# Routed-expert tiles on one Trainium2 core: the copies of the first expert weights go from the vector engine to the scalar engine

## The chip, the core and the metric

The kernel runs on one core of one Trainium2 chip. A core has a matrix engine (TensorE, PE in the rows; its weight loads are listed as PEld), a vector engine (VectorE, DVE), a scalar engine (ScalarE, ACT), a general engine (GpSimd, POOL), and SyncE (SP), which here only issues DMA transfers. The engines run their own instruction streams in order and meet at semaphores. SBUF is the on-chip memory, PSUM the banks into which the matrix engine writes. The metric is device microseconds (us) of one execution; lower is better.

## The reference

A graph attention layer is followed by a layer of routed experts, over 16 graphs of 512 tokens with 128 features.

```python
def _L0_gnn_ref(feat, adj, ...):                 # feat is layernorm(x)
    h = feat @ W
    logits = swap(h @ a_1) + h @ a_2 + (h @ a_12) @ swap(h)
    attention = softmax(where(adj > 0, leaky_relu(logits), NEG_INF))
    return elu(feat @ W_1 + (attention @ feat) @ W_2)

def _L0_ffn_ref(x, gate_w, gate_b, w1, b1, w2, b2, gamma, beta):   # E = 16 experts, K = 2 per token
    topk_vals, topk_idx = top_k(x @ gate_w + gate_b, 2)
    h = relu(einsum('bsh,ehf->bsef', x, w1) + b1)                  # 128 -> 256
    expert_out = einsum('bsef,efh->bseh', h, w2) + b2              # 256 -> 128
    y = x + sum(softmax(topk_vals) * expert_out[topk_idx])
    return layernorm(y) * gamma + beta

x = x + _L0_gnn_ref(layernorm(x), adj, ...)
x = x + _L0_ffn_ref(layernorm(x), ...)
```

The kernel computes only the two experts that each token picks.

## The kernel before

**Two stages.** In the first stage (the function `turns` and the bodies it calls, to about 255 us) the 16 graphs go through the attention. Each token's row is then written twice, once for each of its experts, into bins in DRAM: GpSimd issues 8 indirect transfers per graph (`scatter_row`, line 581, `expert_bins<-row_out,slots` in the rows). The places in the bins come from `slot(g)` on the vector engine, and the 8 transfers of graph g wait for it. The bins are cut into tiles of 128 rows that all belong to one expert. There are NT = 158 tiles, 95 for the graphs 0 to 9 and 63 for the graphs 10 to 15, worked in batches of BT = 4.

**Tile stage, one batch of four tiles.** SyncE loads the token rows (`load_tokens`). The matrix engine transposes them (`tokens_transposes`, line 990), and the scalar engine copies the result out of PSUM (`tokens_copy`, line 776, `xgT<-bank`). The matrix engine multiplies by the first expert weights (`first`, line 1003), and the scalar engine makes the hidden values (`hidden_relu`, line 785, `hidT<-bank,b_cols`, four instructions per pair of tiles). The matrix engine multiplies by the second weights (`second`, lines 1016 and 1018). The vector engine takes each tile's result out of PSUM and adds it to the token row (`out_of`, line 1368, `y<-bank,xg`), and SyncE stores it in DRAM. In step b the matrix engine's order is `first(b)`, `tokens_transposes(b + 2)`, `second(b - 1)`.

**The first weights.** All experts' first weights lie in SBUF in `w1_all`. Which expert a tile has is known only at run time, and each tile's 128x256 block is copied into a ring of WS = 12 places, `w1_cur`, before `first` uses it. Before the change all copies are made by the vector engine (`weights_copy`, line 1337, `w_cur<-w_all` in the rows): 4 in the body of the last graph, 8 behind it, and from there the batch b + 3 at the head of batch b. Each is a `tensor_tensor` maximum of the block with itself, so both of its inputs are in SBUF.

**The end of a graph.** When the results of all tiles of a graph are stored, GpSimd gathers them back: `gather_results(g)`, line 634, `yy<-expert_results,slots`, 8 indirect transfers per graph, 128 in all, all behind the last scatter on GpSimd's queue. The n-th gather (from 0) needs tile 22 + n for the graphs 0 to 9 (n up to 79), and tile 37 + n, at most tile 157, for the graphs 10 to 15, since the tiles of the second group of graphs begin at 95 and their first graph is complete only with tile 117. The vector engine then makes sums and statistics of graph g (`final_stats`, `final_variance`, `variance_eps`, lines 1374 to 1389) behind tile 50 + 17g/2, centres behind the next tile (`centre`, line 1396) and finishes the graph five tiles behind the statistics (`final_newton`, `final_sum`, lines 1414 to 1421 and 1405). The scalar engine takes the root in between (`final_root_of`, line 793), in the batch of tile 57 + 17g/2. For g below 14 this is woven into the tiles; graph 15 ends the kernel (`last_stats`, `last_sum`).

Of the kernel before, what the change touches and what calls it, by code (L numbers as in the profile page):

```python
# [19 lines left out]
def graph_attention_and_routed_experts(nc, x, adj, W, a_1, a_2, a_12, W_1, W_2, gate_w, gate_b, w1, b1, w2, b2,  # L20
# [45 lines left out]
    with ExitStack() as ctx:  # L66
# [144 lines left out]
        s_mm1, s_hr = sem("hidden_done"), sem("hidden_relu_made")  # L211
        s_w1 = sem("expert_w1_copied")
        s_mm2, s_y = sem("expert_out_done"), sem("expert_out_made")
# [208 lines left out]
        def sums_of(g):  # L422

            return acc[:, g % AB, :]

        LATE = 5
        SPLIT_AT = 9
# [215 lines left out]
        def _(act):  # L643
# [135 lines left out]
            def hidden_relu(p):  # L779
# [8 lines left out]
                for t in (2 * p, 2 * p + 1):  # L788
                    experts.ahead(pos(t))

            def final_root_of(g):
                act.wait_ge(s_fvar, g + 1)
                nc.scalar.activation(final_root[:, g % VB, :], final_var[:, g % VB, :], ACT.Sqrt).then_inc(s_root, 1)  # L793
# [19 lines left out]
            for b in range(1, BATCHES):  # L813
                for p in pairs(b):
                    hidden_relu(p)
                if b + 2 < BATCHES:
                    tokens_copy(b + 2)
                if b == 1:
                    rows_copy(g - 1)
# [17 lines left out]
        def _(pe):  # L837
# [155 lines left out]
            def first(b):  # L993

                pe.wait_ge(s_xgt, b + 1)
                for p in pairs(b):
                    if p < 4:
                        pe.wait_ge(*graph_reads[hidden_bank(p)])
                    wait_for(pe, s_hr, p - 3)
                    pe.wait_ge(s_w1, 2 * p + 2)  # L1000
                    for t in (2 * p, 2 * p + 1):
                        for c in range(FC):
                            m1 = mm(hidden_of(t, c), w1_cur[:, t % WS, c * P:(c + 1) * P], xgT[:, t % NB, :], start=True,  # L1003
                                    stop=True)
                    m1.then_inc(s_mm1, 1)
# [57 lines left out]
        def _(dve):  # L1063
# [268 lines left out]
            def weights_copy(t):  # L1332

                e = experts.of(pos(t))
                wait_for(dve, s_mm1, (t - WS) // 2 + 1)
                w = w1_all[:, bass.ds(e, 1), :].rearrange("p a f -> p (a f)")
                V.tensor_tensor(w1_cur[:, t % WS, :], w, w, ALU.max).then_inc(s_w1, 1)  # L1337

            def weights_copies(b):

                for t in batch(b):
                    weights_copy(t)
                    experts.ahead(pos(t))

# [93 lines left out]
            for t in range(NT):  # L1438
                b = t // BT
                if t % BT == 0:  # L1440
                    weights_copies(b + 3)
                out_of(t)
# [92 lines left out]
```

## Time and profile before

| | us |
|---|---|
| median of 3 runs | 500.15 |
| lowest and highest | 499.99 and 501.38 |
| the profiled execution, its time | 500.19 |
| its span in the profile | 498.4 |
| first stage | 0 to about 255 |
| tile stage, first matmul with expert weights to the last result | 255.7 to 465.8 |
| what is left of gathers and final statistics | 465.8 to 498.4 |

The profile gives busy time and idle time per engine, the chain of work that ended last, and a timeline. For a stage with five engines at work the share of busy time does not say what bounds it; the start-to-start distances of the instructions of an engine do, together with the idle time in front of them and its releaser. A GpSimd row of an indirect transfer is the time in which the engine makes the transfer's descriptors, not the time of the data.

### The profile page before, as it was taken

Reading aid. Unit: us, or ns where it says so; the run is one execution under the profiler, and the core shown is the slowest. Engines: PE = TensorE matmul, PEld = TensorE weight load, DVE = VectorE, ACT = ScalarE, POOL = GpSimd, SP = SyncE. Lnnn points to the kernel's source line nnn. Section 1 sums busy time; section 2 is a strip of 40 time slices with the busy share of each in tenths; the row PEclk is TensorE's granted clock in tenths of the full one; section 3 lists DMA queues with packets and bytes.
Section 4 is the critical chain, followed back from the end, with each engine's and each line's share of the span. In section 5 each row is a group of like instructions: output and inputs, shape, how many; then the busy total and the mean of one; then the engine's idle time right before and its main releaser. Section 6 shows DMA issues by size and latency. Waiting matters only on the chain.

```text
span 498.4 us, 11551 instructions
## 1 busy us (share of the span) xinstructions
PE 427.9 (86%) x3197; PEld 364.4 (73%) x3197; DVE 408.4 (82%) x1800; ACT 319.2 (64%) x859; POOL 336.8 (68%) x336
## 2 busy tenths in 40 slices
PE   3789999999999999989989899999999999896000
PEld 3357778777777777768688799999999899896000
DVE  5334799999999989998798788889989999897654
ACT  3578888898878898878746465656564664452000
POOL 2121238878877887866586768877877877787772
PEclk9989999999999999999989899999999999999555
DMA  8633574974554646317300446666666766555422
GB/s 250 200 117 113 198 204 179 312 231 146 171 148 162 230 145 218 134 52 252 97 29 32 124 135 166 170 146 177 171 180 186 195 182 167 160 154 153 106 74 63
DMA packets 82275, 78.84 MB, mean 158 GB/s; under 512 B 7795, under 2 KB 67619, under 8 KB 80934
## 3 DMA queue, kind: packets, MB, share of 16 engines
q1 hardware_dynamic: 73446, 60.99, 41.2%
q0 software_dynamic: 8192, 16.86, 11.5%
q8 instruction: 28, 0.46, 0.4%
q10 hardware_dynamic: 576, 0.26, 0.2%
q14 instruction: 33, 0.27, 0.2%
HBM read 44.44 MB, written 33.65 MB: 157 GB/s over the span
## 4 chain that ended last, share of the span: by engine, by line
DVE 49%; PE 27%; issue 10%; POOL 4%; ACT 4%; DMA 4%; DVEq 1%; POOLq 0%; ACTq 0%; SPq 0%
PE bank L1018 9%; PE bank L1003 8%; DVE bn L1079 5%; POOL yy L634 4%; DVE prob L1095 4%; DMA yy<-expert_results,slots 3%; DVE y L1368 3%; DVE no_edge L1073 3%; DVE w_cur L1337 3%; DVE row_out L1137 2%; DVE z L1108 2%; DVE x_sb L1120 2%; DVE mv L1084 2%; DVE top_no L1250 2%; DVE acc L1396 2%
## 5 line engine op out<-in xcount | busy, mean ns | idle before, releaser
L581 POOL DMA_INDIRECT expert_bins<-row_out,slots x128 | 144.2, 1126 | 39.9 <-issue 32.2
L634 POOL DMA_INDIRECT yy<-expert_results,slots x128 | 140.4, 1097 | 39.0 <-issue 31.1
L785 ACT ACTIVATE hidT<-bank,b_cols 128x128 f32<-128x128 f32 x316 | 86.4, 383 | 49.7 <-PE bank L1003 40.5
L1018 PE MATMUL bank<-w_sb,hidT 128*128 x632 | 94.2, 292 | 0.0
L1018 PEld LDWEIGHTS bank<-w_sb,hidT 128*128 128x128 f32 x632 | 84.6, 195 | 2.3
L1003 PE MATMUL bank<-xgT,w_cur 128*128 128x128 f32 x632 | 79.2, 279 | 4.4 <-issue 2.2
L1003 PEld LDWEIGHTS bank<-xgT,w_cur 128*128 128x128 f32 x632 | 75.1, 195 | 5.4 <-issue 4.5
L879 PEld LDWEIGHTS bank<-vh,probT 128*128 128x128 f32 x512 | 63.2, 192 | 15.1 <-issue 13.9
L871 PE MATMUL bank<-featT,qT 128*128 128x512 f32 x128 | 67.1, 607 | 0.0
L879 PE MATMUL bank<-vh,probT 128*128 128x128 f32 x512 | 65.5, 276 | 0.7 <-ACT probT L666 0.7
L1095 DVE CUSTOM_DVE_ANT_0 prob<-bank,relu 128x512 f32<-128x512 f32 x64 | 42.7, 680 | 25.4 <-ACT relu L671 25.3
L675 ACT ACTIVATE prob<-prob,row_min 128x512 f32<-128x512 f32 x64 | 46.1, 720 | 21.6 <-DVE row_min L1095 21.6
L1337 DVE TENSOR_TENSOR w_cur<-w_all 128x256 f32 x158 | 56.4, 416 | 2.9 <-issue 2.6
L567 POOL TENSOR_SCALAR var_eps<-mv 128x4 f32<-128x4 f32 x32 | 8.7, 271 | 69.1 <-DVE mv L1084 68.8
L1368 DVE SCALAR_TENSOR_TENSOR y<-bank,xg 128x128 f32<-128x128 f32 x158 | 47.1, 342 | 8.2 <-PE bank L1018 8.1
L572 POOL TENSOR_TENSOR rstd<-var_eps,half 128x4 f32<-128x4 f32 x32 | 48.3, 1509 | 4.5 <-ACT feat L716 1.9
L793 ACT ACTIVATE final_root<-final_var 128x4 f32<-128x4 f32 x16 | 3.3, 208 | 66.1 <-DVE final_var L1389 66.1
L671 ACT ACTIVATE relu<-bank 128x512 f32<-128x512 f32 x64 | 37.8, 591 | 10.0 <-PE bank L871 7.8
L666 ACT COPY probT<-bank 128x512 f32<-128x512 f32 x64 | 35.9, 585 | 5.1 <-PE bank L861 5.1
L1016 PE MATMUL bank<-b_sum,ones_bf 96*128 x158 | 35.4, 224 | 3.8 <-DVE y L1368 3.7
L861 PEld LDWEIGHTS bank<-ident,prob 128*128 128x128 f32 x256 | 30.6, 145 | 9.7 <-issue 8.2
L861 PE MATMUL bank<-ident,prob 128*128 128x128 f32 x256 | 36.5, 275 | 0.1
(143 smaller groups left out, 758.6 us busy)
## 6 DMA issues: line engine op xcount, KB each, us to landing
adj_sb<-in_adj_dram SPq DMA_DIRECT2D x16, 1024.0 KB, 6.2
expert_bins<-xg SPq DMA_DIRECT2D x10, 1032.0 KB, 9.4
expert_results<-y SPq DMA_DIRECT2D x78, 128.0 KB
xg<-expert_bins SPq DMA_DIRECT2D x38, 258.0 KB, 3.7
x_sb<-in_x_dram SPq DMA_DIRECT2D x16, 256.0 KB, 7.4
out_dram<-x_sb SPq DMA_DIRECT2D x15, 256.0 KB
expert_bins<-row_out,slots POOLq DMA_INDIRECT x128
w_all<-in_L_ffn_w_dram SPq DMA_DIRECT2D x1, 2048.0 KB, 13.7
```

Of the source, the lines that this page charges most:

```text
L572: nc.gpsimd.tensor_tensor(rstd[:, o:o + TPG], var_eps[:, o:o + TPG], half[:, o:o + TPG], ALU.pow).then_inc(done, 1)
L581: nc.gpsimd.indirect_dma_start(bins[u], bass.IndirectOffsetOnAxis(ap=slots[:, g, i, j:j + 1], axis=0), row_out[:, r, j, i, :], None).then_ ...
L634: nc.gpsimd.indirect_dma_start(yy[:, b, i, j * D:(j + 1) * D], None, results[0:rows, :], bass.IndirectOffsetOnAxis(ap=slots[:, g, i, j:j + 1],
L785: r = nc.scalar.activation(hidT[:, t % NB, c * P:(c + 1) * P], hidden_of(t, c), ACT.Relu, bias=b1_cols[:, bass.ds(e * FC + c, 1)])
L861: last = nc.tensor.transpose(bank[2 + i % 2][:, c * P:(c + 1) * P], prob[:, i, c * P:(c + 1) * P], ident[:, :])
L871: mm(bank[i % 2][:, :], qT[:, b, i * P:(i + 1) * P], featT[:, b, :], start=False, stop=True).then_inc(s_s, 1)
L879: last = mm(bank[6][:, i * P:(i + 1) * P], probT[:, i, c * P:(c + 1) * P], vh[:, b, c, 0:D], start=(c == 0), stop=(c == TPG - 1))
L1003: m1 = mm(hidden_of(t, c), w1_cur[:, t % WS, c * P:(c + 1) * P], xgT[:, t % NB, :], start=True, stop=True)
L1018: m2 = mm(out_psum(t), hidT[:, t % NB, c * P:(c + 1) * P], w2_sb[:, bass.ds((e * FC + c) * D, D)], start=False, stop=(c == FC - 1))
L1095: V.tensor_tensor_reduce(prob[:, i, :], bank[i % 2][:, :], relu4[:, i % 2, :], -ALPHA, 3e38, ALU.add, ALU.min, row_min[:, i:i + 1]).then_i ...
L1337: V.tensor_tensor(w1_cur[:, t % WS, :], w, w, ALU.max).then_inc(s_w1, 1)
L1368: V.scalar_tensor_tensor(out=y[:, y_slot(t), :], in0=out_psum(t), scalar=xg[:, v, D:D + 1], in1=xg[:, v, 0:D], op0=ALU.mult, op1=ALU.add). ...
```

## The change

The scalar engine gets a `weights_copies(b)` of its own and calls it for batch b + 2 behind `tokens_copy(b + 2)`, in every batch from 1 on, so for the tiles 12 to 157. It counts on a semaphore of its own, `s_w1_late`, for which the matrix engine waits from tile 12 on. The vector engine keeps the tiles 0 to 11, whose copies are now `tensor_copy` with one input and without the wait for `s_mm1`, and its 146 other copies go, with the loads of expert numbers that belonged to them (`experts.ahead`).

```diff
+        s_w1, s_w1_late = sem("expert_w1_copied"), sem("expert_w1_copied_late")
...
+        DVE_COPIES = 3 * BT
...
+            def weights_copies(b):
+                for t in batch(b):
+                    e = experts.of(pos(t))
+                    act.wait_ge(s_mm1, (t - WS) // 2 + 1)
+                    nc.scalar.copy(w1_cur[:, t % WS, :],
+                                   w1_all[:, bass.ds(e, 1), :].rearrange("p a f -> p (a f)")).then_inc(s_w1_late, 1)
...
                 if b + 2 < BATCHES:
                     tokens_copy(b + 2)
+                    weights_copies(b + 2)
...
-                    pe.wait_ge(s_w1, 2 * p + 2)
+                    if p < DVE_COPIES // 2:
+                        pe.wait_ge(s_w1, 2 * p + 2)
+                    else:
+                        pe.wait_ge(s_w1_late, 2 * p + 2 - DVE_COPIES)
...
             def weights_copy(t):
                 e = experts.of(pos(t))
-                wait_for(dve, s_mm1, (t - WS) // 2 + 1)
-                w = w1_all[:, bass.ds(e, 1), :].rearrange("p a f -> p (a f)")
-                V.tensor_tensor(w1_cur[:, t % WS, :], w, w, ALU.max).then_inc(s_w1, 1)
+                V.tensor_copy(w1_cur[:, t % WS, :], w1_all[:, bass.ds(e, 1), :].rearrange("p a f -> p (a f)")).then_inc(s_w1, 1)
...
                 for t in batch(b):
                     weights_copy(t)
-                    experts.ahead(pos(t))
...
             for t in range(NT):
-                b = t // BT
-                if t % BT == 0:
-                    weights_copies(b + 3)
                 out_of(t)
```

On the vector engine, around the final statistics of graph 0, in the middle of the tile stage, the order before is this (an ISA row sets the address of the expert; `w_cur<-w_all` is a copy of first weights):

```order
L1374 TENSOR_TENSOR acc<-yy 128x512
L1378 BN_STATS bn<-acc 128x6 x4
L1384 BN_AGGR final_mv<-bn 128x2 x4
L1389 TENSOR_SCALAR final_var<-final_mv 128x4
L1368 SCALAR_TENSOR_TENSOR y<-bank,xg 128x128
L1396 SCALAR_TENSOR_TENSOR acc<-acc,final_mv,gamma_all 128x128 x4
L1337 ISA
L1337 TENSOR_TENSOR w_cur<-w_all 128x256
...
L1368 SCALAR_TENSOR_TENSOR y<-bank,xg 128x128 x4
L1414 RECIPROCAL final_rstd<-final_root 128x4
```

and with the change:

```order
L1383 TENSOR_TENSOR acc<-yy 128x512
L1387 BN_STATS bn<-acc 128x6 x4
L1393 BN_AGGR final_mv<-bn 128x2 x4
L1398 TENSOR_SCALAR final_var<-final_mv 128x4
L1377 SCALAR_TENSOR_TENSOR y<-bank,xg 128x128
L1405 SCALAR_TENSOR_TENSOR acc<-acc,final_mv,gamma_all 128x128 x4
L1377 SCALAR_TENSOR_TENSOR y<-bank,xg 128x128 x4
L1423 RECIPROCAL final_rstd<-final_root 128x4
```

The four copies between the centring and the next four results have gone; nothing else moved.

On the scalar engine, at the root of graph 0, the order before is this:

```order
L785 ACTIVATE hidT<-bank,b_cols 128x128
L776 COPY xgT<-bank 128x512
L793 ACTIVATE final_root<-final_var 128x4
L785 ISA
```

and with the change:

```order
L786 ACTIVATE hidT<-bank,b_cols 128x128
L777 COPY xgT<-bank 128x512
L796 ISA
L796 COPY w_cur<-w_all 128x256
...
L801 ACTIVATE final_root<-final_var 128x4
L786 ISA
```

Four copies now stand between the copy of the tokens and the root, and the root, which waits for the vector engine, stands ahead of the next batch's hidden values and copies.

## Rows read from the trace of the kernel before

**Rows 1.** Page: busy time by engine, and the group of gathers.
```profile
PE 427.9 (86%) x3197; PEld 364.4 (73%) x3197; DVE 408.4 (82%) x1800; ACT 319.2 (64%) x859; POOL 336.8 (68%) x336
...
L634 POOL DMA_INDIRECT yy<-expert_results,slots x128 | 140.4, 1097 | 39.0 <-issue 31.1
```

**Rows 2.** The chain that ended last, its last transfer: start us, us, what.
```profile
489.23 2.42 DMA yy<-expert_results,slots
```

**Rows 3.** Timeline of POOL: start us, us, engine, line, operation [idle before <-releaser].
```profile
274.21 1.10 POOL L581 DMA_INDIRECT expert_bins<-row_out,slots  x1 [0.20 <-issue]
...
297.29 1.01 POOL L581 DMA_INDIRECT expert_bins<-row_out,slots  x1 [1.80 <-DVE slots L1307]
...
311.06 0.99 POOL L634 DMA_INDIRECT yy<-expert_results,slots  x1 [0.30 <-issue]
...
425.45 1.30 POOL L634 DMA_INDIRECT yy<-expert_results,slots  x1 [0.31 <-issue]
```

**Rows 4.** Timeline of DVE and POOL where copies and indirect transfers meet.
```profile
255.53 2.76 DVE L1337 TENSOR_TENSOR w_cur<-w_all 128x256 f32 x8
255.61 3.51 POOL L581 DMA_INDIRECT expert_bins<-row_out,slots  x1 [0.30 <-issue]
...
317.43 1.42 DVE L1337 TENSOR_TENSOR w_cur<-w_all 128x256 f32 x4
317.51 2.15 POOL L634 DMA_INDIRECT yy<-expert_results,slots  x1 [0.30 <-issue]
319.96 0.94 POOL L634 DMA_INDIRECT yy<-expert_results,slots  x1 [0.30 <-issue]
```

**Rows 5.** Stretches: busy us (x instructions) by engine, PEclk, DMA share, GB/s.
```profile
320.00:355.00 35.00, 35.00 (x315) 34.60 (x314) 31.77 (x111) 21.20 (x74) 27.69 (x25) 1.00 0.64 161
355.00:459.00 104.00, 95.86 (x831) 92.17 (x830) 96.25 (x383) 55.64 (x195) 81.69 (x74) 1.00 0.64 172
468.00:490.20 22.20, 0.00 (x0) 0.00 (x0) 10.71 (x47) 0.41 (x2) 17.04 (x17) 0.50 0.32 86
```

**Rows 6.** The chain, one batch of the tile stage: start us, us, what.
```profile
319.60 1.79 PE bank L1003 x16
...
324.06 1.89 PE bank L1003 x16
```

**Rows 7.** Timeline of DVE through one graph's final statistics.
```profile
354.65 0.68 DVE L1374 TENSOR_TENSOR acc<-yy 128x512 f32<-128x512 f32 x1
...
356.81 1.43 DVE L1337 TENSOR_TENSOR w_cur<-w_all 128x256 f32 x4
358.16 0.34 DVE L1368 SCALAR_TENSOR_TENSOR y<-bank,xg 128x128 f32<-128x128 f32 x1
...
359.46 0.86 DVE L1368 SCALAR_TENSOR_TENSOR y<-bank,xg 128x128 f32<-128x128 f32 x3
...
361.84 0.17 DVE L1414 RECIPROCAL final_rstd<-final_root 128x4 f32<-128x4 f32 x1
...
363.69 0.86 DVE L1368 SCALAR_TENSOR_TENSOR y<-bank,xg 128x128 f32<-128x128 f32 x3
```

**Rows 8.** Timeline of ACT in the tile stage.
```profile
320.63 2.17 ACT L785 ACTIVATE hidT<-bank,b_cols 128x128 f32<-128x128 f32 x8 [0.74 <-PE bank L1003]
322.64 0.63 ACT L776 COPY xgT<-bank 128x512 f32<-128x512 f32 x1
...
381.69 0.64 ACT L776 COPY xgT<-bank 128x512 f32<-128x512 f32 x1
382.15 2.24 ACT L785 ACTIVATE hidT<-bank,b_cols 128x128 f32<-128x128 f32 x8
```

**Rows 9.** Groups of ACT: the copy from SBUF to SBUF, busy us, mean ns.
```profile
L709 ACT COPY row_out<-row_out 128x512 f32<-128x512 f32 x16 | 9.6, 602 | 0.0
```

**Rows 10.** Who waited for whom: us in total, times, longest us.
```profile
ACT final_root L793 <- DVE final_var L1389: 66.1, 15, 10.0
...
PE bank L910 <- DVE slots L1307: 2.4, 1, 2.4
```

More of the change, by code:

```diff
@@ L211, in graph_attention_and_routed_experts @@
         s_mm1, s_hr = sem("hidden_done"), sem("hidden_relu_made")
-        s_w1 = sem("expert_w1_copied")
+        s_w1, s_w1_late = sem("expert_w1_copied"), sem("expert_w1_copied_late")
         s_mm2, s_y = sem("expert_out_done"), sem("expert_out_made")
```

## The prediction

> **What bounds the kernel now.** I read the end of the chain first, then the engine found there, then what that engine waits for, and only then the busy shares.
>
> The chain ends in the last gathered transfer. It starts at 489.23 and lands 2.42 us later [rows 2], and behind it there is only the last graph's arithmetic, 498.4 - 489.23 = 9.2 us to the end of the span. So the end is set by when GpSimd issues its last gather. The busy shares don't say so: GpSimd has 68%, PE 86% and the vector engine 82% [rows 1]. They leave out the 0.30 us between two indirect transfers, and so would hide that GpSimd has a full queue. From 274.21 to 489.23 it issues 24 scatters and 128 gathers, one behind the other [rows 3]. The one real wait is 1.80 us for the places of graph 15 [rows 3]. All other gaps are 0.20 to 0.31 us.
>
> A free gather takes 0.94 + 0.30 = 1.25 us [rows 4]. The real pace is slower: from 311.06 to 425.45 80 gathers, 1.43 us each; from there to 489.23 47 gathers, 1.36 us each; over all 178.2 / 127 = 1.40 us. In the last stretch, where no weights are copied, 17 gathers are busy 17.04 us, so 1.00 + 0.30 = 1.31 us [rows 5]. What the long ones have in common is shown by the timelines laid beside each other. A gather that begins at 317.51, just behind the start of four weight copies (317.43, 1.42 us), takes 2.15 us. A scatter that begins at 255.61 in eight copies (255.53, 2.76 us) takes 3.51 us. Each is the free time plus what was left of the copies, within 0.15 us [rows 4]. So GpSimd is held while the vector engine makes these copies.
>
> Beside this runs the tile work. From 320 to 355 PE is busy in 35.00 of 35.00 us [rows 5], and one batch takes 324.06 - 319.60 = 4.46 us [rows 6]: PE bounds the batches there. From 355 to 459 PE is busy in 95.86 of 104.00 us and the vector engine in 96.25 [rows 5]. There the vector engine bounds them. One graph's final work costs it 2.16 us (354.65 to 356.81), then 1.04 for the centring (358.16 to 359.46, less one result of 0.26), then 1.85 (361.84 to 363.69): 5.05 us per 8.5 tiles. A tile costs it a copy, 1.35 / 4 = 0.34 us, and a result, 0.26 us [rows 7]. That makes 8.5 x 0.60 + 5.05 = 10.1 us, against 8.5 x 4.46 / 4 = 9.5 us on PE.
>
> **The change, part by part.** I walk from where the two kernels part.
>
> The twelve copies that stay. They cost between nothing and today's 0.34 us each [rows 7]. They lie at 253 to 258, and graph 15's way to its last scatter goes over the scalar engine there. I take nothing for them, and 0.3 us for the four copies that are no longer in the way at 272: the series of 24 scatters starts at 273.9.
>
> GpSimd loses its holds. A transfer then costs between 1.25 us and the 1.31 us of the last stretch, which still has the sums of a graph (0.68 us with two SBUF inputs) in its way. I take 1.28 for the 24 scatters and 1.30 for the gathers, nearer to 1.31. By that the first gather starts at 273.9 + 24 x 1.28 = 304.6. The places of graph 15 must be there when scatter 17 is due, 273.9 + 20.5 = 294.4. They come at 297.3 today, and PE stood 2.4 us for the places of graph 14 [rows 10], which the vector engine made behind two batches of copies, 2.7 us. I take 2.5 us off: 294.8, a wait of 0.4 us. The first gather is at 305.0 in place of 311.06.
>
> The tiles must keep up with that. Without copies the vector engine has 8.5 x 0.26 + 5.05 = 7.3 us of work in 9.5, so PE bounds all batches, at 4.46 us. The weights at 319.60 [rows 6] are those of batch 11. Tile 117 is in batch 29, whose results leave PE when the weights of batch 31 begin: 319.60 + 20 x 4.46 = 408.8, less 2.0 us for the earlier places, plus 0.9 us for the results: 407.7. Its store takes about as long as the transfer in rows 2, some 2.6 us: 410.3. Gather 80 is the first that needs tile 117. GpSimd would be ready for it at 305.0 + 80 x 1.30 = 409.0. So it waits 1.3 us, and from here the time hangs on the tiles as much as on GpSimd.
>
> From gather 80 on GpSimd is the slower one again, 8 x 1.30 = 10.4 us per graph against 9.5. Last gather: 410.3 + 47 x 1.30 = 471.4. End of the span: 471.4 + 9.2 = 480.6. The profiled execution took 500.19 - 498.4 = 1.8 us more than its span, and is within 0.1 us of the median of 500.15. That gives 482.4, so **482 us**, 3.6% less.
>
> What the scalar engine takes on. Eight hidden-value instructions follow each other in 322.64 - 320.63 = 2.01 us, a copy of 512 columns in 382.15 - 381.69 = 0.46 us [rows 8]. The before trace has no copy of 256 columns from SBUF between other work. Lower bound: the 0.25 us spacing of 128 columns. Upper: the 0.60 us that a 512-column copy from SBUF takes on its own [rows 9]. I take 0.33, between the two spacings by width, since the instructions overlap in rows 8. A batch then costs 2.01 + 0.46 + 4 x 0.33 = 3.8 us of 4.46: hidden by PE, with 0.15 us per copy to spare. At 0.60 it costs 4.9, 0.4 us more than PE, over some 28 batches to tile 117: 12 us, 494. The copies are due one batch and a half after the scalar engine begins a batch: it begins 0.9 + 0.3 us into `first(b)`, half of its 1.79 us [rows 6] and the way to the engine, and ends at about 5.0; `first(b + 2)` begins at 8.9, so 3.9 us of slack. The added wait for `s_mm1` was met a batch earlier and holds nothing.
>
> Behind them stands the root. The scalar engine stood 66.1 us, 15 times, at most 10.0, for the vector engine's variance [rows 10]. So far that delayed hidden values only; now the copies of the next batch stand behind it. With the vector engine in step with PE I expect 1 to 2 us at a root before tile 117, inside the 3.9.
>
> On the holds, the Trainium skill, "SBUF — State Buffer", section "Who interferes with whom", says that a vector instruction with two SBUF inputs contends with a GpSimd instruction that reads SBUF; by that rule the trace agrees with its 3.51 us. The same section infers that `tensor_tensor` does not stall descriptor generation, because that needs the write interface only; by that sentence the long gathers would have another cause and would stay, which is the first rival. It also says that a plain fp32 copy locks GpSimd out in a 2-port mode; that would concern the twelve copies at 253 to 258 only.
>
> **The rivals.**
>
> *The holds are not the copies'.* GpSimd keeps its 1.40 us. Then only its waits shrink: first gather at 311.06 - 1.8 - 0.3 = 309.0, last at 309.0 + 127 x 1.40 = 486.8, time 486.8 + 9.2 + 1.8 = 498, 0.4% less, whatever PE gains. For it: rows 4 hold only two pairs, and the data transfers of the stage could lengthen a transfer's making too. Against it: the two pairs agree in length and in place.
>
> *The scalar engine becomes the bound.* From 0.48 us per copy on, or where loads of expert numbers stand in its queue: 486 to 494. Against it: the overlap in rows 8.
>
> *Slower: the root blocks the copies.* Each root that the scalar engine waits for longer than the slack of 3.9 us makes PE late by the rest, at each of the 8 roots of graphs 0 to 7 before tile 117. To pass 501.6 the tiles must lose 19.6 us, so 2.5 us per root: it decides from waits of 6.4 us on. For it: 66.1 / 15 = 4.4 us on average and 10.0 at most today. Against it: those come from a late vector engine and from the gathers behind tile 157. At 7 us each: 482 + 8 x 3.1 = 507.
>
> *The change does less than it says*, because PE doesn't reach 4.46 us with all engines full: at 4.6, 28 x 0.14 = 4 us more, 486. That is in the range of the forecast.
>
> **How the numbers follow.** Forecast (477 to 487, from 1.25 to 1.33 us per gather and 4.46 to 4.6 us per batch) 0.70. Scalar engine as bound, 0.12. Holds not from the copies, 0.11, half of it within 0.3% and half under. Slower by the root, 0.07. The range for 8 in 10 goes from 476 to 491: it leaves out the last two and a part of the second. A measurement of this kernel tells about 0.3% from no change. Faster by more: 0.70 + 0.12 + 0.05 = 0.87; within: 0.06; slower: 0.07.
>
> **What would show it.** In the profile after: no gather above 1.5 us; gathers at a mean of 1.00 us busy in place of 1.097; first gather at about 305, gather 80 with a wait of a few us for a result or its store, last at about 471; PE busy without gaps to tile 157 at about 450, batches at 4.46 us; the vector engine at 75 to 80% from 355 on; the scalar engine at 80 to 90%, copies 0.3 to 0.4 us apart. Wrong would be: gathers still of 2 us (first rival), PE waiting for `w_cur` from the scalar engine (second), root waits above 4 us before tile 117 (third).

## The result, and the profile after

The changed kernel takes 483.65 us (median of 10 runs, 481.0 to 484.7), the one before, measured beside it, 499.93 us (median of 10). The ratio is 0.966, with a 95% interval of 0.9636 to 0.9685: 3.4% less, where 482 us were forecast. The profiled execution took 485.02 us with a span of 483.2, so it lies 1.4 us above the median. In the last set of runs below one of the six executions of after took 635.85 us, at a mean granted clock of 0.656 where the other five had 0.960 or 0.961; it is left out of the figures.

Page of after, busy time by engine and two groups (line, engine, operation, count | busy us, mean ns | idle before and its releaser):

```profile
PE 424.8 (88%) x3197; PEld 363.3 (75%) x3197; DVE 359.6 (74%) x1654; ACT 362.5 (75%) x1005; POOL 317.6 (66%) x336
...
L635 POOL DMA_INDIRECT yy<-expert_results,slots x128 | 126.8, 991 | 41.4 <-issue 29.6
...
L796 ACT COPY w_cur<-w_all 128x256 f32 x146 | 50.8, 473 | 0.0
```

Against [rows 1] the vector engine is 48.8 us less busy and the scalar engine 43.3 us more; TensorE's work is the same. The gather's mean fell from 1097 to 991 ns, although nothing was changed on GpSimd. Below, after is the changed kernel and before the one before it.

Timeline of POOL in after, the rows that answer to [rows 3], with the last gather of [rows 2] (start us, us, engine, line, operation [idle before <-releaser]):

```profile
274.87 1.10 POOL L582 DMA_INDIRECT expert_bins<-row_out,slots  x1 [0.20 <-issue]
...
296.42 0.96 POOL L582 DMA_INDIRECT expert_bins<-row_out,slots  x1 [1.35 <-DVE slots L1319]
...
307.25 1.30 POOL L635 DMA_INDIRECT yy<-expert_results,slots  x1 [0.50 <-DVE y L1377]
...
409.53 1.22 POOL L635 DMA_INDIRECT yy<-expert_results,slots  x1 [0.30 <-DVE y L1377]
413.27 0.95 POOL L635 DMA_INDIRECT yy<-expert_results,slots  x1 [2.52 <-DVE y L1377]
...
474.05 0.95 POOL L635 DMA_INDIRECT yy<-expert_results,slots  x1 [0.30 <-issue]
```

Three things are to be seen. The first gather starts 3.8 us earlier than before. The 79 gathers from 307.25 to 409.53 are (409.53 - 307.25) / 79 = 1.295 us apart, the 47 from 413.27 to 474.05 1.293 us, where before they were 1.43 and 1.36. And gather 80 (413.27) now stands 2.52 us for a result, where before [rows 3] it followed its neighbour without a wait: from there on the time hangs on tile 117, which ended at 409.1 (416.7 before). The last gather is 15.2 us earlier, and the 9.2 us behind it are the same.

Stretches of after (busy us (x instructions) of PE, PEld, DVE, ACT, POOL, then PEclk, DMA share, GB/s), to lay beside [rows 5]:

```profile
320.00:355.00 35.00, 35.00 (x315) 34.54 (x314) 23.90 (x92) 29.67 (x103) 26.76 (x28) 1.00 0.71 184
355.00:450.00 95.00, 93.19 (x831) 91.57 (x829) 72.49 (x309) 78.88 (x274) 70.83 (x73) 1.00 0.70 186
```

TensorE does its 831 instructions of the second stretch in 95 us where it took 104, and the vector engine has fallen from 93% to 76% there. The chain of after, one row per batch's first products, has them 4.46 us apart nearly all through:

```profile
363.86 1.79 PE bank L1015 x16
368.32 1.79 PE bank L1015 x16
```

What the scalar engine has taken on is seen in its timeline of after:

```profile
326.57 0.64 ACT L777 COPY xgT<-bank 128x512 f32<-128x512 f32 x1
327.04 1.39 ACT L796 COPY w_cur<-w_all 128x256 f32 x4
329.01 2.18 ACT L786 ACTIVATE hidT<-bank,b_cols 128x128 f32<-128x128 f32 x8 [0.59 <-PE bank L1015]
```

Four copies stand in 1.39 us, the last one's own duration included; their starts are 0.306 us apart (331.496, 331.802, 332.109, 332.415 one batch on). Then the engine stands 0.59 us for TensorE: it isn't the bound. Nor are the roots. Who waited for whom in after (us in total, times, longest us):

```profile
DVE y L1377 <- PE bank L1030: 43.6, 32, 2.9
ACT final_root L801 <- DVE final_var L1398: 36.0, 7, 10.1
...
ACT hidT L786 <- PE bank L1015: 19.9, 21, 4.9
```

The vector engine now waits for TensorE. The root's 66.1 us [rows 10] are 36.0, and of these only 2.1 us (375.3) and 1.1 us (384.2) fall before tile 117.

One more thing has changed, early in the tile stage. TensorE waits there for the places of graph 14 [rows 10]. These are its timeline at that wait and the stretch from the first products of batch 3 to those of batch 4 (columns as in the stretches above), before:

```profile
282.20 0.86 PE L910 MATMUL bank<-ident,row_out 128*128 128x128 f32 x4 [2.40 <-DVE slots L1307]
...
277.33:287.34 10.01, 7.61 (x58) 7.17 (x55) 7.01 (x32) 3.23 (x10) 7.88 (x8) 0.83 0.34 102
```

and after:

```profile
282.04 0.63 PE L919 MATMUL bank<-ident,row_out 128*128 128x128 f32 x4 [1.04 <-DVE slots L1319]
...
278.53:286.68 8.15, 6.41 (x58) 5.82 (x55) 4.83 (x25) 5.30 (x17) 6.04 (x7) 1.00 0.43 126
```

Before, TensorE stood for 2.40 us, and from 282.5 to 285.9 its granted clock was 0.50 (1.2 GHz): the same four transposes took 0.86 us in place of 0.63. In after it stood for 1.04 us and kept the clock of 1.00 (2.4 GHz). By the two together the batch is 1.9 us shorter, although a stop of 0.70 us ahead of the router's products (285.77) has come in.

### The profile page after: what moved, and what is told of

It is laid out like the page before. It is cut to its first block, busy times and chain, and to the rows that moved or that the text cites. A ratio compares the mean times of both kernels' runs of the same rounds, so it can differ in the third digit from the quotient of the medians.

```text
span 483.2 us, 11524 instructions
## 1 busy us (share of the span) xinstructions
PE 424.8 (88%) x3197; PEld 363.3 (75%) x3197; DVE 359.6 (74%) x1654; ACT 362.5 (75%) x1005; POOL 317.6 (66%) x336
## 4 chain that ended last, share of the span: by engine, by line
PE 43%; DVE 38%; issue 8%; ACT 4%; POOL 3%; DMA 1%; DVEq 1%; ACTq 1%; POOLq 0%; SPq 0%
PE bank L1030 15%; PE bank L1015 14%; DVE bn L1091 5%; DVE prob L1107 4%; POOL yy L635 3%; DVE no_edge L1085 3%; PE bank L999 3%; DVE row_out L1149 2%; DVE z L1120 2%; DVE x_sb L1132 2%; PE bank L880 2%; DVE mv L1096 2%; DVE top_no L1262 2%; PE bank L1028 2%; DVE x_sb L1128 2%
## 5 line engine op out<-in xcount | busy, mean ns | idle before, releaser
L582 POOL DMA_INDIRECT expert_bins<-row_out,slots x128 | 138.3, 1081 | 39.3 <-issue 32.5
L635 POOL DMA_INDIRECT yy<-expert_results,slots x128 | 126.8, 991 | 41.4 <-issue 29.6
L1030 PE MATMUL bank<-w_sb,hidT 128*128 x632 | 92.5, 288 | 0.0
L1030 PEld LDWEIGHTS bank<-w_sb,hidT 128*128 128x128 f32 x632 | 83.4, 192 | 2.0
L796 ACT COPY w_cur<-w_all 128x256 f32 x146 | 50.8, 473 | 0.0
```

Of the source, the lines that this page charges most:

```text
L582: nc.gpsimd.indirect_dma_start(bins[u], bass.IndirectOffsetOnAxis(ap=slots[:, g, i, j:j + 1], axis=0), row_out[:, r, j, i, :], None).then_ ...
L635: nc.gpsimd.indirect_dma_start(yy[:, b, i, j * D:(j + 1) * D], None, results[0:rows, :], bass.IndirectOffsetOnAxis(ap=slots[:, g, i, j:j + 1],
L796: nc.scalar.copy(w1_cur[:, t % WS, :], w1_all[:, bass.ds(e, 1), :].rearrange("p a f -> p (a f)")).then_inc(s_w1_late, 1)
L1030: m2 = mm(out_psum(t), hidT[:, t % NB, c * P:(c + 1) * P], w2_sb[:, bass.ds((e * FC + c) * D, D)], start=False, stop=(c == FC - 1))
```

## The experiments

Theory A: GpSimd stands still while the vector engine makes these copies. Theory B: only the vector engine's time counts. The first five kernels set the two apart. They ran in several sets, each with the kernel before in it, whose median was 499.66 to 500.18 us; so medians of two sets can be laid beside each other to about half a microsecond.

### Same engine, same time, one input

```
-                V.tensor_tensor(w1_cur[:, t % WS, :], w, w, ALU.max).then_inc(s_w1, 1)
+                V.tensor_reduce(w1_cur[:, t % WS, :], w.rearrange("p (f o) -> p f o", o=1), AX_X, ALU.add).then_inc(s_w1, 1)
```

> The kernel before, with its 158 copies of first weights on the vector engine and at their places, made as sums over an axis of length one: the same values, one SBUF input, 256 columns in and out. Nothing else differs, and the scalar engine makes no copies. In the kernel with extra sums of 256 columns each took about as much of the vector engine as a maximum of two inputs (406 ns against 416), and gathers beside them took 0.959 us against 1.222 us. Theory A (the hold comes from the form of the copy): this one edit in the kernel before gives GpSimd its 1.27 to 1.30 us per gather, gather 80 waits for the result of tile 117 at about 413 to 416, and the time is 487 to 491 us, 10 us or so less than before, though no engine has any work taken off it. Theory B (the engine's time matters, wherever the copies are made): 498 to 501 us.

Measured: 488.87 us against 499.85 of before, ratio 0.980 (0.9742 to 0.9861). In the profile (page, same columns as above):

```profile
PE 427.3 (88%) x3197; PEld 364.6 (75%) x3197; DVE 406.9 (84%) x1800; ACT 319.1 (66%) x859; POOL 311.2 (64%) x336
...
L634 POOL DMA_INDIRECT yy<-expert_results,slots x128 | 123.8, 968 | 48.0 <-issue 28.3
...
L1337 DVE TENSOR_REDUCE w_cur<-w_all 128x256 f32 x158 | 55.0, 406 | 2.9 <-issue 2.9
```

The vector engine is as busy as before (406.9 against 408.4 us), the scalar engine too, and yet 11.0 us are gone. One place from the timeline shows why; it is the counterpart of 317.43 and 317.51 in [rows 4]:

```profile
320.70 1.39 DVE L1337 TENSOR_REDUCE w_cur<-w_all 128x256 f32 x4
320.79 0.94 POOL L634 DMA_INDIRECT yy<-expert_results,slots  x1 [0.30 <-issue]
```

The copies take as long, the gather starts at the same point in them, and it takes 0.94 us in place of 2.15. It isn't one place only. From 262 us on, 29 indirect transfers start in such a run of copies and at least 0.3 us before its end, and none takes over 0.02 us more than the free 0.945. In before there are 36, and 28 of them take 0.2 to 1.2 us more. Theory B falls. The Trainium skill, "SBUF — State Buffer", section "Who interferes with whom", says that `tensor_reduce` never contends with GpSimd on this chip; this trace agrees.

### The vector engine's time given back to the kernel after, without and with a second input

In both, four instructions are added ahead of each batch's results, at the place of the old copies; their outputs go to a spare tile (`spares` counts them).

```
+                if t % BT == 0 and t // BT + 3 < BATCHES:
+                    for i in range(4):
+                        if spares >= 4:
+                            dve.wait_ge(s_spare, spares - 3)
+                        to, w = spare[:, spares % 4, :], w1_all[:, i, :]
+                        V.tensor_reduce(to[:, 0:1], w, AX_X, ALU.add).then_inc(s_spare, 1)
+                        spares += 1
```

> The kernel after, and on the vector engine at the old place of the copies (ahead of the results of each batch, three batches ahead) four extra sums over 256 columns of a first weight, one SBUF input each, one column written to a spare tile that nobody reads. This gives the vector engine back the time that the change took off it, about 4 x 0.33 us per batch, and no second input. Theory A: the gathers keep 1.30 us and stay under 1.5 us, while the vector engine bounds the tiles again at 8.5 x 0.60 + 5.05 = 10.1 us per graph; the result of tile 117 comes at about 415 in place of 409, gather 80 waits for it, and the last gather is at about 415 + 2.6 + 47 x 1.295 = 478.5: 490 us (487 to 492). Theory B (the gain comes from the vector engine's time alone): all of the gain is gone, 498 to 500 us, with gathers of 1.37 to 1.40 us on average.

The other one has this line in its place:

```
+                        V.tensor_tensor(to, w, w, ALU.max).then_inc(s_spare, 1)
```

> The kernel after, and at the same place four extra maxima of a first weight with itself, 256 columns, two SBUF inputs, written to a spare tile that nobody reads: the same vector engine time as in the kernel with extra sums, but the two inputs of the old copies. The scalar engine makes the real copies. Theory A: gathers of 2 us and more come back, 1.38 to 1.42 us per gather, and the time is that of before less what the earlier places bring, 497 to 500 us; it lies 7 to 10 us above the kernel with sums. Theory B: the same time as the kernel with sums, within 1 us.

Measured: 488.0 us (ratio to before 0.9775, 0.9731 to 0.9818) with sums, 497.92 us (0.9959, 0.9936 to 0.9981) with maxima. Timeline with maxima:

```profile
318.38 1.42 DVE L1455 TENSOR_TENSOR spare<-w_all 128x256 f32<-128x256 f32 x4
318.47 2.16 POOL L636 DMA_INDIRECT yy<-expert_results,slots  x1 [0.30 <-issue]
```

and with sums:

```profile
325.88 1.39 DVE L1455 TENSOR_REDUCE spare<-w_all 128x1 f32<-128x256 f32 x4
325.97 0.95 POOL L636 DMA_INDIRECT yy<-expert_results,slots  x1 [0.30 <-issue]
```

The vector engine is busy for about as long (407.1 us with maxima, 405.6 with sums), and the ends are 9.9 us apart. The gathers' means are 1081 and 969 ns. The two kernels differ in the instruction, in its second SBUF input and in the columns written (256 and 1). The sums of the first experiment wrote 256 columns too, so it isn't the columns. Instruction and second input aren't parted by these runs. But after has one instruction, SCALAR_TENSOR_TENSOR, in both forms: the 14 gathers beside nothing but `y<-bank,xg`, one of whose inputs is in PSUM, take 0.945 us on average and at most 0.948, the 6 beside nothing but `x_sb<-acc,final_rstd,x_sb`, whose inputs are both in SBUF, 0.989 and at most 1.064. That speaks for the second input. With sums another thing is to be seen, the price of late tiles. Timeline of POOL with sums, gather 80:

```profile
416.54 0.94 POOL L636 DMA_INDIRECT yy<-expert_results,slots  x1 [7.07 <-issue]
```

Tile 117 ends at 413.9 and gather 80 waits 7.07 us for it. So GpSimd's gain before gather 80 is lost in waiting, and 488.0 against 483.65 is what the vector engine's time was worth once GpSimd is free: 4.4 us by the medians, from two sets of runs. Not all of it is work on a full engine. With sums TensorE again stands 2.39 us for graph 14's places, has the granted clock of 0.50 from 282.0 to 285.4, and takes 10.03 us for that batch. Of the 16.3 us of the change 10 to 11 are the hold (9.9 by this pair, 11.0 by the first experiment) and 4 to 5 what the vector engine's time brings once the hold is gone (4.4 by this pair, 488.87 - 483.65 = 5.2 by the first experiment). By this pair about 2 us are left, by which the kernel with the maxima is faster than before; no run here takes them apart.

### Plain copies in place of maxima

```
-                V.tensor_tensor(w1_cur[:, t % WS, :], w, w, ALU.max).then_inc(s_w1, 1)
+                V.tensor_copy(w1_cur[:, t % WS, :], w).then_inc(s_w1, 1)
```

> The kernel before, with all its 158 copies of first weights still on the vector engine and at their places, but as plain copies with one input. By the trace of after such a copy is spaced 0.202 us where the one with two inputs was spaced 0.335 us, so a graph costs the vector engine 8.5 x (0.20 + 0.26) + 5.05 = 9.0 us, less than the 9.5 us of TensorE. Theory A (GpSimd stands while the vector engine makes such copies, and the tiles must keep up): the window of four copies shrinks from 1.35 to 0.8 us but still holds GpSimd, as it still held the scatters at 254 and 256 in after (1.85 and 2.44 us). I expect gathers about 1.36 us apart, some of them 1.4 to 1.8 us long, the last at about 481, and 491 us (488 to 494). Theory B (only the vector engine's time and TensorE's batches matter, GpSimd isn't held): 484 to 486 us, since TensorE then bounds the tiles as it does in after. A third way, that only instructions with two SBUF inputs hold GpSimd and plain copies don't, gives the same 484 to 486 with no gather over 1.5 us.

And in the kernel after, at the place of the extra maxima, seven plain copies per batch:

```
+                    for i in range(7):
...
+                        V.tensor_copy(to, w).then_inc(s_spare, 1)
```

> The kernel after, and at the same place seven extra plain copies of 256 columns from SBUF to a spare tile that nobody reads, one input each: 7 x 0.202 = 1.41 us per batch, the vector engine time of the four old copies. If plain copies hold GpSimd as those with two inputs do (theory A, wide), gathers are held up to 2 us again and the time is 497 to 500 us, as with the extra maxima. If only two inputs hold it (theory A, narrow), the gathers stay at 1.30 us and the time is that of the kernel with extra sums, 487 to 492 us.

Measured: 492.49 us (ratio 0.9855, 0.9807 to 0.9904) and 504.98 us (1.0121, 1.0063 to 1.0179). Timeline of the first:

```profile
320.86 0.89 DVE L1337 COPY w_cur<-w_all 128x256 f32 x4
320.94 1.62 POOL L634 DMA_INDIRECT yy<-expert_results,slots  x1 [0.30 <-issue]
...
368.43 0.90 DVE L1337 COPY w_cur<-w_all 128x256 f32 x4
368.91 1.03 POOL L634 DMA_INDIRECT yy<-expert_results,slots  x1 [0.30 <-issue]
```

Timeline of the second:

```profile
322.83 1.50 DVE L1455 COPY spare<-w_all 128x256 f32<-128x256 f32 x7
322.92 2.23 POOL L636 DMA_INDIRECT yy<-expert_results,slots  x1 [0.31 <-issue]
```

So plain copies hold GpSimd as well: here a gather takes 0.94 + 0.68 and 0.94 + 1.29 us. Not each is held to the end of the copies: the one at 368.91 starts 0.42 us before they end and loses 0.09. It matters where in the run a transfer starts. In the kernel with seven copies 30 start, from 262 us on, at least 0.3 us before the run's end; 13 of them lose over 1.0 us, and these all start in its first 0.32 us, while the other 17 lose at most 0.12. In the kernel before, plain copies bring tile 117 at 409.3, as early as in after, and the time is still 8.8 us above it, since gather 80 starts at 420.96, straight behind its neighbour: there GpSimd alone is the bound. Seven copies cost more than I expected (505 against 497 to 500). The mean gather is 1109 ns, against 1081 with maxima, and gather 80 comes 4.1 us later (429.87 against 425.80). Why seven short windows cost more than four longer ones I haven't tested.

### The scalar engine's slack

```
+                    n = t - DVE_COPIES
+                    if n >= 4:
+                        act.wait_ge(s_spare, n - 3)
+                    nc.scalar.copy(spare[:, n % 4, :], w1_all[:, bass.ds(e, 1), :].rearrange("p a f -> p (a f)")).then_inc(s_spare, 1)
                     nc.scalar.copy(w1_cur[:, t % WS, :],
```

> The kernel after, with each of the scalar engine's 146 copies of first weights preceded by one more copy of the same weight to a spare tile that nobody reads. This measures the slack of the scalar engine. A batch costs it 2.01 + 0.46 + 8 x 0.306 = 4.92 us against 4.46 us of TensorE. The prediction's rival says that it then bounds the batches: 27 batches to tile 117 lose 0.46 us each, 12.4 us, less the lead of up to 3.9 us that the copies have at the start. The result of tile 117 comes at 418 to 422 in place of 409, gather 80 waits for it, the gathers keep 1.30 us, and the time is 492 to 497 us. If the scalar engine's instructions overlap more than their spacing shows, or if GpSimd bounds everything behind gather 80, 484 to 487 us.

Measured: 500.8 us, ratio to before 1.0017 (0.9988 to 1.0046). Timeline of ACT and the stretch 300 to 420:

```profile
371.45 1.35 ACT L800 COPY spare<-w_all 128x256 f32 x1
371.76 1.35 ACT L801 COPY w_cur<-w_all 128x256 f32 x1
372.07 3.12 ACT L787 ACTIVATE hidT<-bank,b_cols 128x128 f32<-128x128 f32 x8
```

```profile
300.00:420.00 120.00, 113.89 (x970) 108.68 (x969) 73.75 (x284) 120.00 (x418) 85.23 (x88) 1.00 0.66 170
```

The engine has no gap in 120 us, and its batches are 4.93 us apart where no root stands in them, 4.92 by the sum. So that price per copy is right, and an engine with eight copies is the bound that the second rival spoke of. The time was missed by 4 us or more, for what the expectation left out. The batches that hold the router's work (from the tokens' copy at 265 to the one at 300) took 3.9 us longer than in after, so there was no lead to draw on, but a debt; and each root adds about 0.1 us on a full engine. Tile 117 came at 426.3, and gather 80 waited 18.19 us, with gathers of 971 ns. This kernel has no hold and a freed vector engine, and is as slow as before: the last to arrive sets the end.

### The twelve copies that stay

```
-                V.tensor_copy(w1_cur[:, t % WS, :], w1_all[:, bass.ds(e, 1), :].rearrange("p a f -> p (a f)")).then_inc(s_w1, 1)
+                w = w1_all[:, bass.ds(e, 1), :].rearrange("p a f -> p (a f)")
+                V.tensor_tensor(w1_cur[:, t % WS, :], w, w, ALU.max).then_inc(s_w1, 1)
```

> The kernel after, with the twelve copies that stay on the vector engine made again as maxima with two inputs, as before; the other 146 stay on the scalar engine. The prediction took nothing for these twelve. If that holds, the time is that of after within 1 us, 483 to 485, while the scatters at 254 and 256 are held for 2.4 and 3.5 us as before, in place of 1.85 and 2.44. If the way to the last scatter of graph 15 goes over them after all, it is 1.5 to 2.5 us more, 485 to 486.

Measured: 483.4 us (481.7 to 484.4), the same as after. Two scatters took 2.38 and 3.51 us. In after, whose timeline of POOL and DVE follows, the plain copies held them less, but held them:

```profile
254.14 1.85 POOL L582 DMA_INDIRECT expert_bins<-row_out,slots  x1 [0.30 <-issue]
254.26 0.89 DVE L1347 COPY w_cur<-w_all 128x256 f32 x4
256.20 1.49 DVE L1347 COPY w_cur<-w_all 128x256 f32 x7
256.29 2.44 POOL L582 DMA_INDIRECT expert_bins<-row_out,slots  x1 [0.30 <-issue]
```

The hold costs nothing there: behind these scatters GpSimd stands 1.76 and 1.85 us for the vector engine's `mv` in after, 0 and 1.37 us with the maxima, and the series of 24 starts at 274.87 and 274.82.

### Two steps further

First the scalar engine's copies behind its router work, in the batches that have it:

```
                     tokens_copy(b + 2)
+                if b > 4 and b + 2 < BATCHES:
                     weights_copies(b + 2)
...
+                if b <= 4:
+                    weights_copies(b + 2)
+                if b == 4:
                     act.preload_act_table(ACT.Sqrt)
```

> The kernel after, with the scalar engine's copies of first weights moved behind its work for the router (copy of the rows, gate weights, rows out) in batches 1 to 4, where in after they stand ahead of it. In after TensorE stood for 3.5 us in all, four times, 1.2 us at most, for a copy in that work. If the copies ahead of it are what delayed the places of graph 15, they come earlier: last scatter and first gather 0.5 to 1.3 us earlier, and 482.4 to 483.2 us. But gather 80 waits 2.5 us for the result of tile 117 in after, so an earlier first gather alone gives nothing: by that the time is 483.6 us within 0.5, unless the tiles come earlier too.

The same kernel again, with after beside it, and then with the sums of gathered rows made with one input:

> The kernel after itself, unchanged, on the chip of the two kernels below, so that differences under 1 us can be read: 483.7 us, within 0.5.

> The kernel after with the scalar engine's copies of first weights behind its router work in batches 1 to 4, again, with more runs. The first look gave 482.54 us from 4 runs, where after had 483.65 in another set, and its profiled execution was also lucky ahead of the changed code: TensorE was granted full clock from 250 to 260 where all others had 0.83 to 0.90, and there it already led by some 2 to 3 us. Counted from the start of the last graph's first relu (246.9, in after 248.9), the last slots ended 1.5 us earlier than in after and the result of tile 117 1.6 us earlier, of which 1.0 us is there at the first hidden value, ahead of the change. So the edit itself is worth 0.5 to 1 us: 482.7 to 483.2, and unlike the theory that gather 80 absorbs it, tile 117 comes earlier by as much. If only the lucky clock made the difference: the same time as after within 0.3 us.

```
-                V.tensor_tensor(sums_of(g).rearrange("p (a d) -> p a d", a=TPG), yy[:, g % YB, :, 0:D], yy[:, g % YB, :, D:2 * D],
-                                ALU.add).then_inc(s_sum, 1)
+                V.tensor_reduce(sums_of(g).rearrange("p (a d) -> p a d", a=TPG),
+                                yy[:, g % YB, :, :].rearrange("p a (k d) -> p a d k", k=K), AX_X, ALU.add).then_inc(s_sum, 1)
```

> The kernel with the router work first, and the 15 sums of a graph's gathered rows (128x512, two SBUF inputs, 0.68 us) made as sums over an axis of length two: one input of 1024 columns, the same values. They are what still lengthens gathers: those beside such a sum take 1.15 us on average in after, the free ones 0.947. If the hold comes from the two inputs, no gather behind the first is over 1.1 us, the pace behind gather 80 falls from 1.29 to 1.26 us, and 47 x 0.03 = 1.4 us are gained: about 481.5 us. Before gather 80 nothing is gained, its wait for tile 117 grows by about 2 us instead. Against it stands the longer sum, some 1.1 to 1.3 us: if the vector engine's results come later for it, tile 117 and with it all behind is up to 0.5 us later, and the time stays at 482 to 483.

Measured: with the router's work first 482.54 us in the first set; in the last set 482.47 us (ratio 0.9647, 0.9614 to 0.968), after itself 482.63 us (0.9661, 0.9622 to 0.970), with the sums 481.83 us (0.9634, 0.9602 to 0.9667). The order is the expected one, but the intervals overlap, so none of the three is shown faster than another by its time. After and router first are 0.2 us apart, which by the time alone is what was expected if only the clock had made the difference. The traces tell more. From the first hidden value to the end of the last slots it is 35.0 us in both profiles of after, 34.5 in both with the router first, so that step gives 0.5 us at that place. To the result of tile 117 it is 148.4 and 148.0 us in after, 147.9 and 147.8 with the router first. The sums' step shows in the gathers. A late gather of after beside a sum, from its timeline; then, of the last kernel, the gathers' group on the page and such a place from its timeline:

```profile
465.58 0.69 DVE L1383 TENSOR_TENSOR acc<-yy 128x512 f32<-128x512 f32 x1 [4.30 <-DMA yy<-expert_results,slots]
465.63 1.46 POOL L635 DMA_INDIRECT yy<-expert_results,slots  x1 [0.30 <-issue]
```

```profile
L635 POOL DMA_INDIRECT yy<-expert_results,slots x128 | 122.9, 960 | 43.5 <-issue 32.8
```

```profile
415.85 1.23 DVE L1387 TENSOR_REDUCE acc<-yy 128x512 f32<-128x1024 f32 x1
416.25 0.94 POOL L635 DMA_INDIRECT yy<-expert_results,slots  x1 [0.30 <-DVE y L1381]
```

The 21 gathers that overlap such a sum in the kernel with the router first (last set) take 1.07 us on average and at most 1.39, the 25 in the last kernel 0.943 and at most 0.947, though the sum itself is longer (1.23 us in place of 0.68). From gather 80 to the last the pace is (470.26 - 411.24) / 47 = 1.256 us in place of 1.278, 1.1 us in all. That is little more than the spread: the other profile with the router first has 1.266, and those of after have 1.293 and 1.287. Before gather 80 nothing is gained, as its wait for tile 117 grew from 2.48 to 3.87 us.

One part of the expectation missed: three gathers behind the first still take over 1.1 us. They stand beside another instruction with two SBUF inputs, for instance here in the last kernel (timeline of POOL and DVE):

```profile
308.61 1.35 POOL L635 DMA_INDIRECT yy<-expert_results,slots  x1 [0.31 <-DVE y L1381]
309.58 0.68 DVE L1370 SCALAR_TENSOR_TENSOR x_sb<-x_sb,beta_all 128x512 f32<-128x512 f32 x1
```

## Why the prediction was right

The path was the one forecast. Three sizes on it were off: the places of graph 15, the way from tile 117 to gather 80, and TensorE's granted clock, for which the forecast had no term.

- **What bounds it.** Right. GpSimd's queue, with the last gather as the end, and the hold as what stretches it. Sums with one input in place of maxima with two took 11.0 us off, with no work moved. The two pairs of [rows 4] are not the whole of it, though: of the 36 transfers of before that start in a run of copies some are held to its end and 8 lose under 0.1 us.
- **The pace without holds.** 1.30 forecast, 1.295 and 1.293 measured. What is still in it are other instructions of the vector engine with two SBUF inputs, such as the sums of a graph.
- **Start of the gathers.** Forecast 305.0, measured 307.25. The series of 24 began at 274.87, not 273.9: this execution had its first hidden value 1.0 us later than the one before (260.63 against 259.65), ahead of the copies that moved. Scatter 17 waited 1.35 us for graph 15's places where 0.4 was taken: it started at 296.42 (forecast 294.8, before 297.29). Of the 2.5 us taken off for these places 0.9 came, or 1.8 counted from the first hidden value. And a scatter took 1.30 us, not 1.28.
- **TensorE's clock.** The forecast put the whole gain up to graph 15's places down to the vector engine's two batches of copies. The result shows two parts: TensorE's wait for graph 14's places fell from 2.40 to 1.04 us, not to nothing, and the 3.4 us at a granted clock of 0.50 behind it are gone. From the first products of batch 0 to those of batch 11 it is 62.1 us in place of 63.7. So the tiles gained 1.6 us where 2.0 were taken, near the mark with one cause too few: that is luck.
- **Tile 117 and gather 80.** That the time would hang there was right, with a wait of 2.52 us (forecast 1.3). Tile 117 came at 409.1 (forecast 407.7; 1.0 us of the difference is the late start). The term that was mis-sized is the way from its result to the gather: 2.6 us were taken from the gathered transfer in [rows 2], 4.2 were measured (413.27 - 409.1). With the extra sums the same way took 2.6 us (413.9 to 416.5), so 2.6 is possible. SyncE issued the store at once in both (409.10 and 413.96), so the difference lies behind its issue. From 405 to 419 the DMA moved 205 GB/s in after and 170 with the sums; whether that slowed it, and which transfer lies in the way, isn't shown. 1.4 + 1.6 us later, less 0.3 for the pace, gives the last gather at 474.05 in place of 471.4. About half of this is the profiled execution, 1.4 us above the median; in the other profile of after the last gather starts at 471.56.
- **The scalar engine.** A copy at 0.306 us, forecast 0.33: hidden behind TensorE with 0.6 us to spare per batch. By the prediction's own terms it bounds from (4.46 - 2.01 - 0.46) / 4 = 0.50 us per copy on, not from 0.48. Doubled, they are the bound, at the batch time that the sum gives. The slack of 3.9 us, on which the prediction also leaned, isn't there in the batches with the router's work: 3.9 us were lost in these when the copies were doubled. In after itself TensorE's weight loads wait 3.5 us, four times, for `x2T`, a copy in the router's work, but before it was already 3.1 us, three times. New in the tile stage are stops of 0.25 us at 274.56 and of 0.70 at 285.77 ahead of the router's products; with the router first the earlier one is gone, and 0.5 us came back.
- **The roots.** 1 to 2 us of wait before tile 117 were forecast, 2.1 and 1.1 came. The slower rival had nothing to stand on.
- **The twelve copies and PE.** Nothing for the twelve: right, with them as maxima the time is the same. Batches at 4.46 us: right, though TensorE is not without gaps (93.19 of 95 us busy from 355 on). The vector engine at 76% and the scalar engine at 83% from 355 on lie in the forecast bands.
- **The rule that spoke against it.** The Trainium skill, "SBUF — State Buffer", section "Who interferes with whom", infers that `tensor_tensor` leaves descriptor generation (GpSimd's work for an indirect transfer) alone. By that the maxima would have cost only their own time, and the kernels with extra sums and extra maxima would be equal. They differ by 9.9 us, so here the measurement decides against that sentence.

## What to carry to other kernels

When an indirect transfer on GpSimd takes much longer now and then, lay its timeline beside the vector engine's: the form of what runs there (two SBUF inputs, or a plain copy) can cost more than its time, and a sum over an axis of length one copies at the old speed without the hold. Price work that is moved to another engine by the spacing of its instructions, and add up that engine in each stage, the busiest batches too, not only the steady ones. When two queues run nearly level, find the one item for which one waits for the other (here gather 80 and tile 117): from there the later of the two sets the time, and a gain on one side ahead of it is only a longer wait.

## What the runs showed of the hardware

- An instruction's busy time on the scalar engine isn't its price. The same copy of 128x256 has a mean of 473 ns in after and of 1210 ns with the copies doubled, at the same 0.306 us from start to start: on the full engine the records of neighbours overlap for longer.
- On the vector engine 256 columns from SBUF to SBUF are spaced 0.202 us as a plain copy and some 0.33 us as a maximum or a sum over an axis of length one. A plain copy holds an indirect transfer for up to its whole run (1.29 us), and sometimes hardly at all (0.09 us); in the kernel with seven copies only transfers that start in the first 0.32 us of a run lose over 1 us.
- TensorE's granted clock fell to 0.50 for 3.4 us behind its wait of 2.40 us before and of 2.39 us with the extra sums, and stayed at 1.00 behind the wait of 1.04 us at the same place in after. A wait that is made shorter can give back more than its length.
- Two profiles that differ by 1 to 3 us needn't differ by their edit. Ahead of the scalar engine's first copy of weights TensorE's mean granted clock from 250 to 260 was 0.83 to 0.90 in twelve of the thirteen profiles, a mixture of its 1.2 and 2.4 GHz, and 1.00 in the first one with the router first. These are that stretch in after and in that one (columns as in the stretches above):

```profile
250.00:260.00 10.00, 8.12 (x56) 7.51 (x55) 9.47 (x57) 3.61 (x8) 8.50 (x7) 0.84 0.09 29
```

```profile
250.00:260.00 10.00, 8.13 (x81) 7.58 (x79) 8.15 (x45) 4.85 (x15) 8.17 (x7) 1.00 0.12 36
```

That execution was the fastest of its kernel, 479.93 us against a median of 482.54. Counted from the first hidden value, tile 117 comes within 0.1 us in the two profiles with the router first.
